# Moving the choice weights' normalisation two units later on VectorE, ahead of GpSimd's row scatters

**Trace summary.** How to read it: one execution, slowest core, us unless ns; L and a number is a source line. 1 busy time by engine, 2 the same in 40 slices (tenths; PEclk the granted TensorE clock), 3 DMA queues, 4 the chain that set the end, 5 groups by cost and what they waited for, 6 DMA issues and landing times. The chain is left out here.

```text
span 756.9 us, 14679 instructions
## 1 busy us (share of the span) xinstructions
PE 736.7 (97%) x4710; PEld 660.4 (87%) x4710; DVE 575.6 (76%) x1736; ACT 510.9 (67%) x1270; POOL 479.8 (63%) x548
## 2 busy tenths in 40 slices
PE   8899999999999999999999999999999999999997
PEld 4679888888889898889888989999989999999996
DVE  5888979797888887766798666777767777767684
ACT  4787777787777775677436665666767666667762
POOL 5667678677967685336355774567555756656553
PEclk9999999999999999999999999999999999999999
DMA  6001000000101099600112453476977876767644
GB/s 198 11 13 36 15 22 15 21 23 15 42 29 29 15 282 266 157 15 20 38 29 49 120 188 93 104 175 145 230 164 177 197 174 153 149 161 163 134 65 137
DMA packets 102692, 76.99 MB, mean 102 GB/s; under 512 B 6918, under 2 KB 101466, under 8 KB 102618
## 3 DMA queue, kind: packets, MB, share of 16 engines
q1 hardware_dynamic: 91858, 63.41, 29.7%
q0 software_dynamic: 10608, 12.61, 10.8%
q10 hardware_dynamic: 152, 0.06, 0.0%
HBM read 51.36 MB, written 24.69 MB: 100 GB/s over the span
## 5 line engine op out<-in xcount | busy, mean ns | idle before, releaser
L714 POOL TENSOR_SCALAR probs<-probs,inv_sum 128x256 f32<-128x256 f32 (+1 forms) x239 | 140.5, 601 | 154.3 <-DVE inv_sum L1528 148.8
L1220 ACT ACTIVATE probs<-probs,neg_max 128x128 f32<-128x128 f32 (+3 forms) x256 | 143.1, 559 | 112.6 <-DVE neg_max L1522 111.5
L885 PE MATMUL s<-k_heads,q_heads 128*128 128x256 f32 (+2 forms) x576 | 138.0, 360 | 2.2 <-DVE neg_max L1522 1.9
L1522 DVE CUSTOM_DVE_ANT_0 probs<-s,mask 128x128 f32<-128x128 f32 (+3 forms) x256 | 120.1, 485 | 14.4 <-PE s L885 10.1
L776 POOL DMA_INDIRECT moe_sum_dram<-late,slot_tokens x63 | 103.0, 1635 | 25.7 <-ACT late L1308 12.8
L1537 DVE TENSOR_TENSOR probsT<-t,probsT 128x384 fp32r<-128x384 f32 (+2 forms) x192 | 101.3, 548 | 15.6 <-ACT probsT L1235 15.4
L1235 ACT ACTIVATE probsT<-t 128x384 fp32r<-128x384 f32 (+2 forms) x192 | 90.1, 487 | 16.2 <-PE t L1041 16.0
L885 PEld LDWEIGHTS s<-k_heads,q_heads 128*128 128x128 f32 x576 | 90.8, 189 | 8.4 <-DVE neg_max L1522 4.8
L1041 PE MATMUL t<-ident,probs 128*128 128x128 f32 x640 | 94.5, 274 | 2.6 <-POOL probs L714 1.7
L1041 PEld LDWEIGHTS t<-ident,probs 128*128 128x128 f32 x640 | 73.4, 140 | 8.8 <-POOL probs L714 3.5
L885 PE MATMUL zb<-probsT,v_heads 128*128 128x512 f32 (+2 forms) x351 | 69.1, 341 | 1.4 <-DVE probsT L1537 0.6
(11 more groups left out here) (277 smaller groups left out, 1654.9 us busy)
## 6 DMA issues: line engine op xcount, KB each, us to landing
x_slots_dram<-mask SPq DMA_DIRECT2D x1, 8480.0 KB, 42.3
late<-x_slots_dram SPq DMA_DIRECT2D x32, 265.0 KB, 4.5
late<-in_L_ffn_weg_dram SPq DMA_DIRECT2D x63, 128.0 KB
late<-in_L_ffn_weu_dram SPq DMA_DIRECT2D x63, 128.0 KB
late<-in_L_ffn_wed_dram SPq DMA_DIRECT2D x63, 128.0 KB
moe_sum_dram<-mask SPq DMA_DIRECT2D x2, 1152.0 KB, 7.0
raw_qk<-in_L_ffn_wq_dram SPq DMA_DIRECT2D x16, 128.0 KB, 2.3
raw_o<-in_L_ffn_wo_dram SPq DMA_DIRECT2D x8, 256.0 KB, 2.7
```

Source lines behind the costliest of these rows:

```text
L714: pool.tensor_scalar(piece, piece, rinv[:, u % 2, i:i + 1], 1.0, ALU.mult, ALU.mult).then_inc(p_norm, 1)
L885: m = pe.matmul(dst, lhs(a), rhs(b), start=first and i == 0, stop=last_ and i == 2, skip_group_check=skip)
L1220: act.activation(piece, piece, ACT.Exp, bias=nmax[:, u % 2, i:i + 1], scale=-1.0, accum_out=rsum[:, u % 2, i:i + 1]).then_inc(e_done, 1)
L1522: ve.tensor_tensor_reduce(pr[:, u % 2, P_OFF[i]:P_OFF[i] + width], bS[i % 2][:, 0:width], mask_t[:, S - width:S], INV_SCALE, BIG, ALU.add, ...
```

**Starting point.**

| what | before |
|---|---|
| time, median of 3 | 759.36 us |
| the profiled execution's own time | 758.66 us |
| its span in the trace | 756.9 us |
| PE busy | 736.7 us (97%) |
| DVE busy | 575.6 us (76%) |
| ACT busy | 510.9 us (67%) |
| POOL busy | 479.8 us (63%) |
| mean granted TensorE clock | 0.999 |

**Task.**

```python
router_logits = xf @ gate_w.T
probs = jax.nn.softmax(router_logits, axis=-1)
_, sel = jax.lax.top_k(probs + bias_e, K)                 # K = 4
rw = jnp.take_along_axis(probs, sel, axis=-1)
rw = rw / jnp.maximum(jnp.sum(rw, axis=-1, keepdims=True), NORM_MIN)
cw = jnp.zeros((T, E), jnp.float32).at[jnp.arange(T)[:, None], sel].set(rw)
...
hmid = jax.nn.silu(g) * u * cw[:, :, None]
moe_y = jnp.einsum('tei,eih->th', hmid, wed).reshape(B, S, H)
```

**Change tried.** The sum over the experts (`tensor_reduce` of `match`) moves from unit 38 into `route_0` of unit 40. The row sum, the maximum, the reciprocal, the token number's copy and the product move into `route_1` of unit 40, behind `z_part`. `rows_done`, on which every scatter of POOL and a weight load of SP wait, was raised with the slots' copy in unit 39 and is now raised with the product in unit 40. The first five scatters stand in POOL's list in unit 40 as before.

```diff
@@ step of DVE, unit n >= 30 @@
                     guests(n, 4)
                     down_lo(n, 1)
                     inner_lo(n)
-                    route_m(n)
                     for ch in chs[:2]:
                         chunk(ch, it)
                     z_part(n, it)
@@ route_0 @@
                 if n == RANKS + 2:
...
                     ve.tensor_scalar(et_t[:, 0:1], et_t[:, 0:1], float(E - 1), None, ALU.min).then_inc(et_done, 1)
-
-            def route_m(n):
-
-                if n == RANKS:
                     ve.wait_ge(weighed, 1)
-                    weights = x2r[:, :, D + 1 + TOPK:ROW]
-                    then(ve.tensor_reduce(weights, match, AX.X, ALU.add))
-                    then(ve.tensor_reduce(rsm[:, 3], weights, AX.X, ALU.add))
-                    then(ve.tensor_scalar(rsm[:, 0], rsm[:, 3], 1e-12, None, ALU.max))
-                    then(ve.reciprocal(rsm[:, 1], rsm[:, 0]))
-                    then(ve.tensor_tensor(weights, weights, rsm[:, 1].unsqueeze(2).to_broadcast([P, NT, TOPK]), ALU.mult))
-                    then(ve.tensor_copy(x2r[:, :, D], slot_t[:, 1:1 + NT]))
+                    then(ve.tensor_reduce(x2r[:, :, D + 1 + TOPK:ROW], match, AX.X, ALU.add))
@@ route_1 @@
                     ve.tensor_scalar(idx, top8[:, :, 0:TOPK], -1.0, None, ALU.add).then_inc(idx_done, 1)
-                    ve.tensor_copy(x2r[:, :, D + 1:D + 1 + TOPK], top8[:, :, 0:TOPK]).then_inc(rows_done, 1)
+                    then(ve.tensor_copy(x2r[:, :, D + 1:D + 1 + TOPK], top8[:, :, 0:TOPK]))
+                if n == RANKS + 2:
+                    weights = x2r[:, :, D + 1 + TOPK:ROW]
+                    then(ve.tensor_reduce(rsm[:, 3], weights, AX.X, ALU.add))
+                    then(ve.tensor_scalar(rsm[:, 0], rsm[:, 3], 1e-12, None, ALU.max))
+                    then(ve.reciprocal(rsm[:, 1], rsm[:, 0]))
+                    then(ve.tensor_copy(x2r[:, :, D], slot_t[:, 1:1 + NT]))
+                    ve.tensor_tensor(weights, weights, rsm[:, 1].unsqueeze(2).to_broadcast([P, NT, TOPK]),
+                                     ALU.mult).then_inc(rows_done, 1)
```

**Estimate beforehand.** TensorE was taken to set the pace where the change acts; -1.6 us of waiting won back and +2.6 us of waiting for GpSimd gave about +1 us, 760.3 us, with 757.0 to 763.3 us expected 8 times in 10.

**Effect.** The edit hardly moved the run time (+0.23%).

| | before | after |
|---|---|---|
| time, median | 759.85 us (34 runs) | 761.87 us (34 runs) |
| ratio to before, 95% interval | | 1.0023 (1.0012 to 1.0033) |
| the profiled execution's own time | 758.66 us | 759.42 us |
| its span in the trace | 756.9 us | 757.6 us |

The change costs 0.23%, some 1.7 us (0.9 to 2.5 by the interval): small, but clear of zero, and inside the range that was given.

A forecast was written before the change was run, and what follows sets the result against it.

The forecast's parts named there:

- a gain of 1.6 us on VectorE's side: Unit 38: TensorE wins back most of its 1.74 us wait for key heads once VectorE's weights block leaves; 1.6 us kept.
- a wait of 2.6 us on GpSimd's: Ahead of the eight transposes: TensorE wants probability rows near 465.0, GpSimd has them about 467.5; about 2.6 us lost.
- the weights' small operations: Unit 40, behind zT on VectorE: about 1.7 us, mostly falling into a later wait of VectorE for ScalarE.
- what stands between the last scatter and the eight transposes: GpSimd after the last scatter near 461.8: w_kv (1.05 and 2.39 us), four probability rows (0.84 and 1.33 us), to about 467.5.
- slack won by VectorE: VectorE after unit 38: the rest of the removed 3.00 us block becomes slack, absorbing unit 40's 1.20 us reduction.
- The slot rows: Read back once all scatters landed: come near 467 and hide behind TensorE's wait for the probability rows.
- the prediction's slower case: Unit 40 takes back the 1.6 us; slot rows and expert weights land some 2 us later still: 764.5 us; slower 0.14.

**Why the prediction was right.**

It forecast about +1 us, too little to measure, out of a gain of 1.6 us on VectorE's side and a wait of 2.6 us on GpSimd's. The kernel became 1.7 us slower (ratio 1.0023, 1.0012 to 1.0033), which 34 runs of each kernel did tell from nothing. The mechanism, late scatters that make TensorE wait for GpSimd's rows, was right; both terms were too large, and the stated range, 757.0 to 763.3 us, would have held any outcome from 2.4 us faster to 3.9 us slower than the 759.36 us it started from.

**The main cause.** GpSimd works off a fixed list, and the 32 row scatters stand in it one behind the other, about 1.27 us each, with only two conversions of w_o between them. The change makes the first wait for the finished weights; it starts at 417.90 us in place of 408.29. Before, GpSimd stood idle for 4.21 us behind the last scatter and for 1.39 us ahead of its last probability rows for unit 45, and had these ready 2.6 us before TensorE wanted them: 8.2 us of slack. A delay of 9.61 us is more than that: the rows are ready at 467.94 us, TensorE wanted them near 466.2, waits 1.78 us and loses 2.00 us in all. With the late start of the scatters alone, and VectorE's work left where it was, TensorE waited 0.92 us there; with VectorE's work moved alone and the scatters early it didn't wait, and the ratio was 0.9984; with the late scatters kept and the rows scaled ahead of the w_kv conversion the wait was gone too, and the ratio was 1.0004.

**The slack is a threshold.** 5.7 us of idle work on GpSimd ahead of the first scatter cost nothing that could be measured on the kernel before (ratio 1.0005, 0.9988 to 1.0023) and took the changed kernel to 1.0113. The prediction added up what stands between the last scatter and the eight transposes, and came out on the right side of it: rows at 467.5 us forecast, 467.94 found. That it came so close is in part luck. VectorE's zT (its half of the attention output, ahead of the weights' small operations) was forecast at 414.2 us and stood at 415.24; the small operations behind it were priced at 1.7 us and took 1.06.

**The gain was mis-sized: 0.3 us where 1.6 were forecast.** That TensorE wins back just its wait of 1.74 us when the weights leave unit 38 was right: it came 1.91 us earlier. The step that failed is the next one, that the 1.20 us sum at the head of unit 40 would fall into slack won by VectorE. There was no such slack. The first operation of the projections moved up by 2.83 us (388.81 for 391.64), but VectorE's half of zT by only 1.85 (391.50 for 393.35): it waited there 0.78 us for ScalarE's half, which comes out of TensorE's own attention matmuls. So VectorE moved ahead by no more than TensorE (its copy of the next transposed probabilities stood at 393.95 in place of 395.58), and TensorE waited for it in unit 39 where it had not before, 0.33 us ahead of the score matmuls. Unit 39 took back 0.50 us. In unit 40 the sum delayed VectorE's inverse sums and row maxima, ScalarE waited for them 0.49 and 0.65 us (none and 0.28 before), and TensorE for ScalarE's rows: 1.28 us in place of 0.30, and 1.12 us of lead lost. With the sum put back into unit 38 that wait was 0.30 us again.

**The wait was mis-sized: 2.0 us where 2.6 were forecast.** This follows from the first error. GpSimd's end was forecast nearly exactly; but TensorE was 0.3 us ahead when it came to the wait, not 1.6, and so had less to wait for. A lead that TensorE wins upstream is lost again at a point where it has to wait for GpSimd in any case: it stands in the forecast's sum once as a gain and once as a part of the wait, and drops out. What is left is when GpSimd's rows are ready against when the kernel before wanted them, 466.58 us. That was forecast as 0.9 us and is 1.4; with the 0.22 us by which this trace runs ahead even before the change, and some 0.1 us until the transposes are under way, it makes the 1.7 us found.

**The slot rows** did not bind, as forecast: SyncE asked for them at 463.90 us in place of 454.36, and when the wait for the probability rows was taken away, no wait appeared ahead of their transposes. Nor did the expert weights, which the prediction's slower case had landing too late: SyncE asked for those behind the slot rows from 465.27 us on in place of 457.10, and from the transposes at 468.00 to 550 us TensorE shows no further wait. The Trainium skill, "DMA: Bandwidth & Descriptors", section "Anatomy of one DMA — SWDGE (gpsimd) path", puts the fixed cost of a GpSimd DMA at about 2.0 us, mostly the receipt of the write; the traces agree in size, with 1.67 us from the end of the last scatter's instruction (452.69) to SyncE's read before the change, and 1.55 us (462.35 to 463.90) after.

**What to carry to other kernels.**

Where an engine works off a fixed list, a longer wait in front of a back-to-back block is a delay of everything behind the block: count the idle time between the block and the first result that the bounding engine wants, and compare the delay with it. Work moved off a busy engine's path in one place only helps if that engine has slack where the work arrives; having won time upstream isn't slack, if the engine it serves has moved up by as much. For effects of 0.2%, the start of one recurring matmul followed through two traces locates each gain and loss to about 0.1 us, where even 12 timed runs can leave the sign open; but a trace is one execution, and what it shows ahead of the change has to be looked at too.

**What the hardware showed that was not expected.**

- The clock can amplify a wait. With 5.7 us of idle work on GpSimd added to the changed kernel, TensorE waited 5.78 us; behind that the granted clock was 0.50 (1.2 GHz) from 473 to 477 us, and eight transposes took 1.97 us. In the changed kernel, behind a wait of 1.78 us, the clock stayed at 1.00 and the same transposes took 1.09 us. The longer wait cost 2.9 us more than its own length, the shorter one 0.2 us. A dip also came without a wait: in the trace of the kernel with VectorE's work moved alone, ahead of anything that was changed, the granted clock was 0.85 from 358 to 362 us and 0.72 from 362 to 366 with TensorE shown busy throughout, and the execution lost 1.6 us there; the same stretch of the other traces has none. Such dips are as large as the effect under study.
- The same small VectorE operations ran faster in their new place: the maximum over 128x8 took 0.69 us in unit 38 and 0.17 in unit 40, the product over 128x32 0.33 and 0.19 us. In unit 38 GpSimd was at work on elementwise operations (389.48 to 392.73 us), and the maximum ended at 390.79, next to the end of one of them at 390.77; in unit 40 GpSimd was idle. The forecast of 1.7 us for the small operations was read off the slow ones of unit 38. The other way round, the 128x256 comparison behind zT took 0.41 us while GpSimd was idle, and 0.63 when the change moved it up next to GpSimd's w_qk operation (391.22 to 392.51). The Trainium skill, "GPSIMD Engine Reference", section "Key points", says that GpSimd shares its SBUF interfaces with VectorE, with contention for some VectorE instructions; the rows agree, though no run here isolated it. The 1.20 us sum took the same time in both places.
